# Two-layer cross-attention: queries stored once and split by the first attention, first norm's scale and shift applied to rows, W1 and b1 read as they are

### What does this kernel compute?

```python
# x (32, 100, 512), ctx (32, 722, 384), 16 heads of 32, FFN 512 -> 2048 -> 512
def _L0_xattn_ref(x, xf, Wq, bq, Wk, bk, Wv, bv, Wo, bo, ln_g, ln_b, W1, b1, W2, b2):
    q = (x @ Wq + bq).reshape(B, Tx, HEADS, HEAD_DIM).transpose(0, 2, 1, 3)
    k = (xf @ Wk + bk).reshape(B, Txf, HEADS, HEAD_DIM).transpose(0, 2, 1, 3)
    v = (xf @ Wv + bv).reshape(B, Txf, HEADS, HEAD_DIM).transpose(0, 2, 1, 3)
    probs = jax.nn.softmax(jnp.einsum('bhqd,bhkd->bhqk', q * SCALE, k), axis=-1)
    attn = jnp.einsum('bhqk,bhkd->bhqd', probs, v)
    out = attn.transpose(0, 2, 1, 3).reshape(B, Tx, D) @ Wo + bo
    mu, var = jnp.mean(out, axis=-1, keepdims=True), jnp.var(out, axis=-1, keepdims=True)
    h = (out - mu) * jax.lax.rsqrt(var + LN_EPS) * ln_g + ln_b
    h = jax.nn.gelu(h @ W1 + b1, approximate=False)
    return x + out + h @ W2 + b2

def _L1_xattn_ref(q_feat, kv_feat, ...):      # one head, both inputs normalised
    qn, kvn = _layer_norm(q_feat, g_q, be_q), _layer_norm(kv_feat, g_kv, be_kv)
    ...
    return q_feat + softmax((qn @ Wq.T + bq) @ (kvn @ Wk.T + bk).T) @ (kvn @ Wv.T + bv) @ Wd.T + bd
```

### Which lines change?

The queries part no longer touches W1, b1 and the norm's scale and shift. It stores fp32 queries once, from a buffer with two slots, and does not wait at its end for the stores; the first attention waits for them ahead of its first query load. A spacer tile keeps that buffer clear of the tiles that the next part writes first. The first attention loads the fp32 queries into the LO half of its tile, and in each batch ScalarE copies them rounded to the HI half and VectorE subtracts, one instruction each over 128 x 800 elements. In the token part the first norm becomes two VectorE instructions a tile, one that subtracts the mean and multiplies by the scale's row, one that multiplies by the inverse deviation and adds the shift's row. W1 is read from the input in blocks of 128 columns and b1 from the input.

```diff
         xT = s.sb("q_xT", [P, 2, 2, DC, TOK], F32R)
-        q32 = s.sb("q_q32", [P, DC, TOK])
-        q_hl = s.sb("q_q_hl", [P, 2, 2, DC, TOK], F32R)
         pt = [s.psum(f"q_pt{i}", [P, BANK]) for i in range(4)]
         pq = [s.psum(f"q_pq{i}", [P, BANK]) for i in range(4)]
-        w1 = s.sb("q_w1", [P, DC, d.F])
-        ln_g, ln_b, ln_b_wide = s.sb("q_ln_g", [P, DC]), s.sb("q_ln_b", [P, DC]), s.sb("q_ln_b_wide", [P, DC, P])
-        b1 = s.sb("q_b1", [1, d.F])
-        ln_loaded, w1_loaded, w1_scaled, w1_stored = (s.sem(f"q_{n}") for n in ("ln_loaded", "w1_loaded", "w1_scaled", "w1_stored"))
-        ln_b_ready, b1_in_psum, b1_done = s.sem("q_ln_b_ready"), s.sem("q_b1_in_psum"), s.sem("q_b1_done")
-        stores = s.sems("q_stores", 2)
+        s.sb("q_gap", [P, 11776])
+        q32 = s.sb("q_q32", [P, 2, DC, TOK])
+        stores = keep.q_stored
         xT_in_psum, xT_hi, xT_lo = s.sem("q_xT_in_psum"), s.sem("q_xT_hi"), s.sem("q_xT_lo")
-        q_in_psum, q_ready, q_hi, q_lo = (s.sem(f"q_q_{n}") for n in ("in_psum", "ready", "hi", "lo"))
-        assert DC * BANK == d.F
+        q_in_psum, q_ready = s.sem("q_q_in_psum"), s.sem("q_q_ready")
         block = ctx.enter_context(nc.Block())
-        def all_steps(eng, step, feed_forward):
+        def all_steps(eng, step, between=None):
...
             step(Batch(0, 1))
-            feed_forward()
+            if between:
+                between()
             with eng.Fori(1, STEPS // 2 - 1) as pair:
...
-            def store_w1():
+            def load_contexts():
                 for par in range(2):
                     load_context(sp, io, keep, Batch(0, par))
-                for k in range(DC):
-                    sp.wait_ge(w1_scaled, k + 1)
-                    sp.dma_start(keep.W1_dram[:, :, k, :].rearrange("j p n -> p j n"),
-                                 w1[:, k, :].rearrange("p (j n) -> p j n", n=P)).then_inc(w1_stored, 16)
             def store(i):
-                sp.wait_ge(q_lo, (i.n + 1) * DC)
-                for hl in range(2):
-                    sp.dma_start(keep.q_dram[hl, :, bass.ds(i.n * TOK, TOK)].rearrange("(c p) n -> p c n", p=P),
-                                 q_hl[:, i.par, hl].bitcast(F32)).then_inc(stores[i.par], 16)
+                sp.wait_ge(q_ready, (i.n + 1) * DC)
+                sp.dma_start(keep.q_dram[:, bass.ds(i.n * TOK, TOK)].rearrange("(c p) n -> p c n", p=P),
+                             q32[:, i.par]).then_inc(stores[i.par], 16)
...
-            for t, v in ((ln_g, column(io.ln_g)), (ln_b, column(io.ln_b)), (b1, io.b1.rearrange("(o n) -> o n", o=1))):
-                sp.dma_start(t[:], v, allow_slow_non_contiguous=True).then_inc(ln_loaded, 16)
-            for k in range(DC):
-                sp.dma_start(w1[:, k, :], io.W1[P * k:P * (k + 1), :]).then_inc(w1_loaded, 16)
-            all_steps(sp, step, store_w1)
+            all_steps(sp, step, load_contexts)
             store(Batch(STEPS // 2 - 1, 1))
-            sp.wait_ge(b1_done, DC)
-            sp.dma_start(keep.b1_dram[:], b1[:]).then_inc(w1_stored, 16)
-            sp.wait_ge(w1_stored, 16 * (DC + 1))
-            for par in range(2):
-                sp.wait_ge(stores[par], 32 * (STEPS // 2))
...
-            def bias_products():
-                pe.wait_ge(ln_b_ready, 1)
-                pe.wait_ge(w1_loaded, 16 * DC)
-                pe.wait_ge(q_ready, 2 * DC)
-                for k in range(DC):
-                    for c in range(DC):
-                        last = nc.tensor.matmul(pq[c][:], ln_b_wide[:, k, :], w1[:, k, BANK * c:BANK * (c + 1)],
-                                                start=k == 0, stop=k == DC - 1)
-                    last.then_inc(b1_in_psum, 1)
-                pe.wait_ge(b1_done, DC)
             turn(Batch(0, 0))
-            all_steps(pe, step, bias_products)
+            all_steps(pe, step)
...
                     rows_hi(i.next())
-                wait(act, stores[i.par], i.pair * 32)
+                wait(act, stores[i.par], i.pair * 16)
                 for c in range(DC):
                     act.wait_ge(q_in_psum, i.n * DC + c + 1)
-                    wait(act, q_lo, (i.n - 1) * DC + c + 1)
-                    nc.scalar.activation(q32[:, c, :], pq[c][:, 0:TOK], ACT.Identity, bias=keep.bqs0[:, c:c + 1],
+                    nc.scalar.activation(q32[:, i.par, c, :], pq[c][:, 0:TOK], ACT.Identity, bias=keep.bqs0[:, c:c + 1],
                                          scale=d.SCALE).then_inc(q_ready, 1)
-                    act.wait_ge(q_ready, i.n * DC + c + 1)
-                    nc.scalar.activation(q_hl[:, i.par, HI, c, :], q32[:, c, :], ACT.Copy).then_inc(q_hi, 1)
-            def scale_w1():
-                for k in range(DC):
-                    act.wait_ge(b1_in_psum, k + 1)
-                    nc.scalar.activation(w1[:, k, :], w1[:, k, :], ACT.Copy, scale=ln_g[:, k:k + 1]).then_inc(w1_scaled, 1)
             rows_hi(Batch(0, 0))
-            all_steps(act, step, scale_w1)
+            all_steps(act, step)
...
                     rows_lo(i.next())
-                for c in range(DC):
-                    dve.wait_ge(q_hi, i.n * DC + c + 1)
-                    nc.vector.tensor_tensor(q_hl[:, i.par, LO, c, :], q32[:, c, :], q_hl[:, i.par, HI, c, :].bitcast(F32),
-                                            ALU.subtract).then_inc(q_lo, 1)
-            def b1_out():
-                dve.wait_ge(b1_in_psum, DC)
-                for c in range(DC):
-                    part = slice(BANK * c, BANK * (c + 1))
-                    nc.vector.tensor_tensor(b1[:, part], pq[c][0:1, :], b1[:, part], ALU.add).then_inc(b1_done, 1)
-            dve.wait_ge(ln_loaded, 3 * 16)
-            nc.vector.tensor_copy(ln_b_wide[:], ln_b[:].unsqueeze(2).to_broadcast([P, DC, P])).then_inc(ln_b_ready, 1)
             rows_lo(Batch(0, 0))
-            all_steps(dve, step, b1_out)
+            all_steps(dve, step)
...
-        Q_LOADS = 6 * 16
+        Q_LOADS = 3 * 16
+        q_hi, q_lo = s.sem("a_q_hi"), s.sem("a_q_lo")
...
                 wait(sp, scores_done, (b.n - 1) * PAIRS)
-                for hl in range(2):
-                    src = keep.q_dram[hl, :, bass.ds(b.n * N, N)].rearrange("(c p) n -> p c n", p=P)
-                    dst = qn[b.par][:].bitcast(F32)
-                    sp.dma_start(dst[:, 0, hl], src).then_inc(q_loaded[b.par], 16)
-                    sp.dma_start(dst[0:64, 1, hl], src[64:P]).then_inc(q_loaded[b.par], 16)
-                    sp.dma_start(dst[64:P, 1, hl], src[0:64]).then_inc(q_loaded[b.par], 16)
+                if b.n == 0:
+                    for par in range(2):
+                        sp.wait_ge(keep.q_stored[par], 16 * (B // PER_STEP // 2))
+                src = keep.q_dram[:, bass.ds(b.n * N, N)].rearrange("(c p) n -> p c n", p=P)
+                raw = qn[b.par][:, :, LO].bitcast(F32)
+                sp.dma_start(raw[:, 0], src).then_inc(q_loaded[b.par], 16)
+                sp.dma_start(raw[0:64, 1], src[64:P]).then_inc(q_loaded[b.par], 16)
+                sp.dma_start(raw[64:P, 1], src[0:64]).then_inc(q_loaded[b.par], 16)
...
                 if p == 0:
-                    pe.wait_ge(q_loaded[b.par], (b.pair + 1) * Q_LOADS)
+                    pe.wait_ge(q_lo, b.n + 1)
                 if p % 2 == 0:
...
+            def queries_hi(b):
+                if not there(b):
+                    return
+                act.wait_ge(q_loaded[b.par], (b.pair + 1) * Q_LOADS)
+                nc.scalar.activation(qn[b.par][:, :, HI], qn[b.par][:, :, LO].bitcast(F32), ACT.Copy).then_inc(q_hi, 1)
             def spread(b, q):
...
                 exp(b, 7)
+                queries_hi(nxt)
                 value_out(nxt, 1)
...
                 nc.vector.tensor_copy(rexp[:, q % 2], inv[:, q % 2].unsqueeze(2).to_broadcast([N, 4, DH])).then_inc(inv_ready, 1)
+            def queries_lo(b):
+                if not there(b):
+                    return
+                dve.wait_ge(q_hi, b.n + 1)
+                nc.vector.tensor_tensor(qn[b.par][:, :, LO], qn[b.par][:, :, LO].bitcast(F32), qn[b.par][:, :, HI].bitcast(F32),
+                                        ALU.subtract).then_inc(q_lo, 1)
...
                 row_max(b, 9)
+                queries_lo(nxt)
                 fill_lo(far, 3)
...
                 wait(sp, w1_lo, g * FC + j - 1)
-                sp.dma_start(w1_raw[:, j % 2], keep.W1_dram[j]).then_inc(w1_loaded[j % 2], 16)
+                sp.dma_start(w1_raw[:, j % 2], chunks(io.W1)[:, :, P * j:P * (j + 1)]).then_inc(w1_loaded[j % 2], 16)
...
             sp.dma_start(b2_row[:], row(io.b2)).then_inc(bias_loaded, 16)
-            sp.dma_start(b1[:], column(keep.b1_dram[0]), allow_slow_non_contiguous=True).then_inc(bias_loaded, 16)
+            sp.dma_start(b1[:], column(io.b1), allow_slow_non_contiguous=True).then_inc(bias_loaded, 16)
+            for n, v in enumerate((io.ln_g, io.ln_b)):
```

(24 more changed lines are left out.)

### What did one profiled run look like?

The page is one execution under the profiler, slowest core; times in us unless marked ns, Lnnn a source line. Parts: engine busy times, 40 slices in busy tenths (PEclk is TensorE's granted clock), DMA queues, the critical chain, the costliest instruction groups (busy, mean ns, idle before and its releaser), DMA issues. The chain is left out here.

```text
span 2938.6 us, 62873 instructions
## 1 busy us (share of the span) xinstructions
PE 2781.8 (95%) x24484; PEld 2385.9 (81%) x24484; DVE 1668.9 (57%) x3349; ACT 1601.4 (54%) x3442; POOL 253.8 (9%) x345
## 2 busy tenths in 40 slices
PE   7889999999999999999999969999999998499999
PEld 5777888888888888888888858888888887399998
DVE  4336666666666666666666654545444544366664
ACT  2536666666666666666666653433333333377775
POOL 0000000000000000000000000212121213122221
PEclk8989999999999999999999979999999999699999
DMA  7732212121212121212121013241414130745552
GB/s 249 255 104 51 50 41 55 36 58 33 60 31 60 31 60 31 60 30 60 31 60 42 19 53 115 72 103 37 103 36 104 36 92 15 188 141 159 151 158 68
DMA packets 238292, 230.29 MB, mean 78 GB/s; under 512 B 131284, under 2 KB 197204, under 8 KB 237525
## 3 DMA queue, kind: packets, MB, share of 16 engines
q1 hardware_dynamic: 238038, 226.68, 27.9%
HBM read 176.67 MB, written 49.97 MB: 77 GB/s over the span
## 5 line engine op out<-in xcount | busy, mean ns | idle before, releaser
L1006 DVE TENSOR_REDUCE a_nmax<-a_ps 100x1 f32<-100x722 f32 x512 | 459.4, 903 | 88.2 <-PE a_ps L760 83.4
L897 ACT ACTIVATE a_pr<-a_ps,a_nmax 100x722 f32<-100x722 f32 x512 | 440.3, 861 | 22.5 <-DVE a_nmax L1006 17.3
L742 PE MATMUL a_ps<-wv_hl,a_cT 128*128 128x512 f32 (+1 forms) x1728 | 436.9, 400 | 0.0
L1014 DVE COPY a_pT<-a_ps 128x300 f32<-128x300 f32 x512 | 239.4, 468 | 230.4 <-PE a_ps L773 227.1
L773 PE MATMUL a_ps<-ident,a_pr 100*128 100x100 f32 (+1 forms) x3072 | 360.4, 253 | 8.0 <-ACT a_pr L897 2.7
L742 PEld LDWEIGHTS a_ps<-wv_hl,a_cT 128*128 128x128 f32 (+1 forms) x1728 | 304.0, 182 | 71.7 <-issue 0.3
L773 PEld LDWEIGHTS a_ps<-ident,a_pr 100*128 100x128 f32 (+1 forms) x3072 | 289.7, 138 | 66.2 <-issue 54.5
L888 ACT ACTIVATE a_pT<-a_ps 128x300 f32<-128x300 f32 x512 | 215.9, 422 | 187.4 <-PE a_ps L773 185.3
L1293 PE MATMUL t_ring<-t_zT,t_w 128*128 128x320 f32 x1920 | 294.0, 308 | 0.1
L1293 PEld LDWEIGHTS t_ring<-t_zT,t_w 128*128 128x128 f32 x1920 | 287.4, 187 | 7.5 <-DVE t_zT L1454 0.8
L1299 PE MATMUL t_acc<-t_w,t_h_hl 128*128 128x512 f32 x1200 | 292.0, 395 | 0.0
(11 more groups left out here) (158 smaller groups left out, 3904.4 us busy)
## 6 DMA issues: line engine op xcount, KB each, us to landing
cn<-in_ctx_dram SPq DMA_DIRECT2D x32, 960.0 KB
b_cn<-in_ctx_dram SPq DMA_DIRECT2D x32, 960.0 KB
t_w_raw<-W_scaled SPq DMA_DIRECT2D x80, 256.0 KB, 2.7
queries<-q_q_hl SPq DMA_DIRECT2D x16, 800.0 KB, 6.2
a_qn<-queries SPq DMA_DIRECT2D x64, 200.0 KB, 5.3
a_qn<-queries SPq DMA_DIRECT2D x128, 100.0 KB, 5.5
folded_queries<-t_wide SPq DMA_DIRECT2D x10, 960.0 KB, 12.5
b_tq<-folded_queries SPq DMA_DIRECT2D x64, 150.0 KB
```

The source lines that it names most:

```text
L742: last = nc.tensor.matmul(out[0:rows_of(t), :], cT[b.par][:, x, k, P * t:P * t + rows_of(t)], keep.wv_hl[:, y, k, :], start=(k, x, y) == ( ...
L897: nc.scalar.activation(pr[:, h % 4, :].rearrange("n (c m) -> n c m", c=2), scores(h % 2), ACT.Exp, bias=nmax[:, b.par, h:h + 1], accum_out ...
L1006: nc.vector.tensor_reduce(nmax[:, b.par, h:h + 1], scores(h % 2), AX.XY, ALU.max, negate=True).then_inc(max_ready, 1)
L1014: nc.vector.tensor_copy(pT[:, (h // 4) % 2, h % 4, 0:TB, :], turned_half(h, 0)[:, 0:AV].rearrange("p (t n) -> p t n", n=N)).then_inc(pT_re ...
```

### What were the times without the change?

| what | value |
|---|---|
| time, median of 3 runs | 2947.12 us (2942.35 to 2951.72) |
| profiled execution: time / span | 2940.36 us / 2938.6 us |
| PE busy (share of the span) | 2781.8 us (95%) |
| DVE busy | 1668.9 us (57%) |
| ACT busy | 1601.4 us (54%) |
| POOL busy | 253.8 us (9%) |
| mean granted TensorE clock | 0.975 |

### Did it help?

Change in run time: -0.49%.

The changed kernel takes 2934.52 us (median of 6 runs, 2932.09 to 2935.39) against 2947.15 us before (median of 6, 2942.35 to 2951.72): ratio 0.9951, 95% interval 0.9938 to 0.9965, faster by 12.6 us. The profiled executions differ by less: 2934.82 us against 2940.36 us, spans 2932.9 and 2938.6 us.

A forecast was written before the change was run, and what follows sets the result against it. TensorE, busy 95% of the span, was taken to set the time. Terms of -33 us (queries), +20 (boundaries), +6 (clock) and +2 (token part's start) sum to -5 us; forecast 2941 us, range 2928 to 2954 us.

The forecast's parts named there:

- The queries part: Ahead of the first attention: bias products, their waits, x-row waits, the gap and lower-clock matmuls give back about 33 us.
- The gap: Between queries and attention: 8.85 us idle, mostly waiting for the last stores, falls to about 2 us; 7 us back.
- The query split: First attention: two instructions of about 1 us each per batch, where TensorE waits for neither; counted nothing, at worst 0.3 us a batch.
- The token part: Token groups: the two-instruction norm costs 20 us at boundaries, 6 us of clock and 2 us at the start.
- the boundaries: Where token groups end: the norm costs 1.0 us more a tile, 5 us a boundary, 20 us over four.
- 6 for clock: Behind the token group boundaries: a TensorE gap of 6 us may cost clock afterwards, 6 us over all boundaries.
- The part's start: Start of the token part: a TensorE gap may cost clock afterwards, 2 us.
- The sum of -5 us: Whole kernel: -33 us in queries, +20 at boundaries, +6 clock, +2 at the token part's start; predicted 2941 us.

The follow-up runs named there:

- the norm part alone: The kernel before without the fold of W1 and b1 and with the two-instruction norm, queries still split, stored twice and waited for: 2948.23 us, ratio 0.9996.

### Why the change is faster, and by more than the traces said

The change is faster because it wins more ahead of the first attention than its norm loses in the token part. In the first two traces, 32.6 us are won ahead of the first attention, 17.6 us of it by the removed bias products and the waits around them; 26.0 us are lost in the first four token periods (608.9 against 582.9 us), with 1.2 us more after them, because the norm became two VectorE instructions; 1.7 us are won by the attention and 1.4 us lost at the token part's start. That leaves 5.7 us. (A token period is the time from one group's first transpose of the norm to the next group's.) The timed gain is 12.6 us. The further 6.9 us come from the kernel before, whose executions differ by up to 23.5 us: its first trace lay low among them. Five traces of it have a mean span of 2945.6 us, two of the changed kernel 2932.7 us, which is 12.9 us less. Of these, 4.7 us are stops of TensorE in the token part, which two of the five traces hold (three stops, 23.4 us of longer periods) and neither trace of the changed kernel does. These traces come from several chips, and the median of the kernel before differed by 5.5 us between two of them, so the 12.9 us are a rough figure.

- The forecast was 2941 us and the time is 2934.5 us: inside the range, with the right sign, and half of the gain missed. The likeliest outcome named was a time within 0.3% (0.48); it came out 0.49% faster, which had 0.38.
- The queries part was forecast at -33 us: 17.6 us for the bias products and their waits, 5 us for x rows and starts, 7 us at the gap, 4 us of clock. Measured: the attention begins 32.6 us earlier; the gap fell from 8.85 to 2.05 us, and 8.2 us are left for x rows, starts and clock, where 9 us stood. That step held.
- The gap, in which TensorE stands between queries and attention, was called "mostly the wait for the last stores". With only that wait put back into the changed kernel the gap was 5.35 us: the wait is 3.3 of 6.8 us, the split and the second store ahead of it are the rest. The time rose by 4.4 us between medians of four runs that overlap, the span of the trace by 2.3 us. The size held, its cause was half right.
- The queries part and the norm part help each other, which the forecast had not seen. With the norm part alone, where queries are still split and stored twice, TensorE waited 4.68 us for x rows, mostly because their load was issued 3.2 us later, behind those stores; in the changed kernel it waited 0.77 us. So storing once wins 7.5 us on the kernel before (2948.3 to 2940.8 us) and about 13.7 us on a kernel with the norm part (2948.2 to 2934.5 us). Of the 6.2 us between the two, 3.9 us are this wait and 1.3 us the slower transposes behind it (2.92 against 1.59 us).
- The query split was forecast to cost nothing. Its two instructions take 0.86 and 0.98 us in each batch, and TensorE's longest group of waits in the attention is 16.4 us where it was 16.3 us. That held, since both stand where their engines idle.
- The token part was forecast at +28 us: 20 for the boundaries, 6 for clock, 2 at its start. Measured in the trace, it is 28.6 us. TensorE's wait at a boundary grew from 1.21 to 6.00 us, 19 us over four boundaries: five tiles, each with 1.45 us of norm where it had 0.46 us. Behind the boundaries 4.7 us are lost; behind the first it was 1.6 us, with a granted clock of 0.50 for 4.3 us. The part's start costs 5.0 us, 1.4 us before the first transposes and 3.6 us in the first group, and not 2: that term was mis-sized. With the norm put back to one instruction, scale and shift left out, the kernel took 2906.3 us, 28.3 us less, though W1 was still read from the input in short rows. The mechanism held. The Trainium skill, "VectorE: DVE Perf Modes", section "What auto-detection actually checks", has VectorE take the perf mode 2×_2P where a single source and the destination are in SBUF. The trace agrees in direction: an fp32 instruction of 128x512 takes 0.55 us with one source and 0.75 us with two, 1.4 times as long. So the norm pays for a second instruction and also for each being of the slower kind.
- The sum of -5 us is near the 5.7 us of the traces partly by luck: the start of the token part cost 3.0 us more than forecast, the boundaries and what follows them 2.3 us less, and the attention won 1.7 us that had not been counted.
- The step that failed is the last: this sum, read from one trace of 2940.4 us, was taken off the median of 2947. The trace lay low: 25 further runs had a median of 2948.3 us and reached from 2934.5 to 2958.1 us. In five traces of the kernel before, the one at 2957.8 us has two stops of TensorE (6.31 and 4.94 us), the one at 2950.0 us has one (6.11 us, its period 153.08 instead of 145.4 us), and those at 2940.4, 2941.6 and 2947.3 us have none. The last of these has a span 5.7 us longer than the one at 2941.6 us, by smaller pieces, so stops are not all of the spread.
- The changed kernel has no stops, and as far as the runs go its longer boundary is not the reason. With the one-instruction norm the boundary wait was 1.21 us, as in the kernel before, and still TensorE stops for no more than 0.6 us in the token part of its trace, the four runs lie within 3.7 us, and the timed gain (28.3 us) is no smaller than the gain between the traces (26.1 us). The stops and the wide spread go with the fold of the norm into W1 and b1. The two kernels that keep it have stops in three of six traces, one of them with only the queries part changed (4.66 us, period 153.03 us), and ten runs of them reach over 14.5 and 17.1 us. The four kernels without it have none in five traces, and ten runs of one of them reach over 6.2 us. Without the fold the token part reads W1 from the input in short rows, and the instructions ahead of it are fewer; no run takes these apart, and the one-instruction kernel has only one trace and four runs.
- Why TensorE stops is not shown. All four long stops come between the first and the second product of a group with W1 (each twelve matmuls), 5.4 us after the group's first transpose, when VectorE has written all that the second needs. All lie in the third or fourth group, the ones that the loop reaches by a jump back; in the kernel before, the store of folded queries is still landing then (13 to 15 us from its issue). The Trainium skill, "Runtime: NRT & Kernel Launch", section "Instruction fetch mechanics", says that the sequencer fetches instructions in blocks over a DMA queue of its own, and that a jump to a block not at hand forces a fetch before work goes on. The traces agree that there is such a queue (q8, 188 packets, 3.08 MB), but they show no fetch in a stop: no packet of it is under way in any of the four. The packet before begins 0.4 to 0.8 us after the group's first transpose and has landed before the stop; it took 4.2, 3.9 and 3.0 us ahead of three stops and 1.0 us ahead of the fourth, as it also does where no stop follows, and in the kernel with the one-instruction norm it took 2.8 and 3.3 us in the third and fourth group without a long stop behind it. The next begins 3.1 to 4.1 us after TensorE has gone on. No run here moved the store or unrolled the loop, so this stays open.

### What carries over to other kernels?

Before a fold that is done once is replaced by work in every tile, look where the tile's engine runs without a pause and who waits for its last instruction: 1 us more of VectorE time in each of five tiles became about 6 us of lost TensorE time at every boundary, clock included, and 28 of 33 us won elsewhere were spent on it. Work of the same size placed where an engine idles was free. When a trace lies 7 us off the median of the timed runs, take two or three more traces before a forecast is built on it; what differs between them is a term of the sum. And when a cause is found for one effect (here the longer boundary), check it against the run that takes the cause away: if the other effect stays, it has another cause.

### What did the runs show of the hardware?

- TensorE can stop for 4.7 to 6.3 us between two products with all inputs of the second ready, in some executions of the same program and not in others; with the clock lost behind it a stop cost 6.5 to 9.2 us.
- After an idle 6.0 us the granted clock was 0.50 for 4.3 us; after an idle 1.21 us at the same place it had stayed at 1.00.
- Transfers wait for their turn at the issuing engine: behind query stores that wait for the split and are issued twice, the load of x rows was issued 3.2 us later, and TensorE waited 4.68 us for it instead of 0.92 us.
